# Transposes and shared weights of the last expert layer moved into the attention block before it, blocks without GpSimd's drain, and a bias product in 16-bit pieces

### What does this kernel compute?

```python
def _L1_ffn_ref(x, gate_w, gate_b, w1, b1, w3, b3, w2, b2, ws1, bs1, ws3, bs3, ws2, bs2):
    DIM, INTER, E, TOPK, SHARED_INTER = 256, 256, 8, 2, 512
    xt = x.reshape(-1, D)
    logits = (xt @ gate_w.T + gate_b).astype(jnp.float32)
    scores = jax.nn.softmax(logits, axis=-1)
    top_w, top_i = jax.lax.top_k(scores, TOPK)
    gate_dense = jnp.sum(jax.nn.one_hot(top_i, E) * top_w[..., None], axis=1)

    def expert(w1e, b1e, w3e, b3e, w2e, b2e):
        h = jax.nn.silu(xt @ w1e.T + b1e) * (xt @ w3e.T + b3e)
        return h @ w2e.T + b2e
    outs = jax.vmap(expert)(w1, b1, w3, b3, w2, b2)
    y = jnp.einsum('etd,te->td', outs, gate_dense)
    z = jax.nn.silu(xt @ ws1.T + bs1) * (xt @ ws3.T + bs3) @ ws2.T + bs2
    return (y + z).reshape(Bq, Sq, D)
...
x = _layernorm(x + _L1_xattn_ref(...), axis=-1)
x = _layernorm(x + _L1_ffn_ref(...), axis=-1)
```

### What does the change do?

- Block 0 and block 1 end with `no_gpsimd_drain=True`.
- Block 1 transposes the tiles of sequences 0 to 3 in its turn 11 and those of sequences 4 and 5 behind its last turn; ScalarE copies them to `ZNT_1`. `route_tokens` of the last layer transposes the last two sequences only.
- The router's weights and the three shared weights are loaded in block 1, into space that held the results of the layer before (`LATER_01`).
- Gates and output biases are split on DVE into three bf16 pieces each. The bias product takes 96 rows of bf16 instead of 9 rows of f32; the gates are transposed by a bf16 matmul with the identity.
- Token rows in DRAM (`rows`, `results`) lie in the order (t p) instead of (p t), in all expert layers.

```diff
-    with nc.Block() as block:
+    with nc.Block(no_gpsimd_drain=True) as block:
...
-    token = np.arange(P)[:, None] * NT + np.arange(NT)[None, :] + 1
+    token = np.arange(NT)[None, :] * P + np.arange(P)[:, None] + 1
...
-        rows = g.rows_dram.rearrange("(p t) d -> p t d", t=NT)
+        rows = g.rows_dram.rearrange("(t p) d -> p t d", p=P)
...
+    def pieces_of_bias(dve, step):
+        dve.wait_ge(g.pieces_loaded, 16)
+        step(dve.memset(g.CWS[:], 0.0))
+        for j in range(3):
+            own = slice(ROWS * j, ROWS * (j + 1))
+            for _ in range(j):
+                step(dve.tensor_copy(g.B2L[own, :], g.B2[own, :]))
+                step(dve.tensor_tensor(g.B2[own, :], g.B2[own, :], g.B2L[own, :], ALU.subtract))
+            step(dve.tensor_copy(g.B2S[own, :], g.B2[own, :]))
+
+    def pieces_of_gates(dve, step):
+        for i in range(3):
+            own = slice((E + 1) * i, (E + 1) * (i + 1))
+            last = dve.tensor_copy(g.CWS[:, :, :, own], g.CW[:].unsqueeze(2).broadcast_to([P, NT, 3, E + 1]))
+            if i < 2:
+                step(last)
+                step(dve.tensor_tensor(g.CW[:], g.CW[:], g.CWS[:, :, 0, own], ALU.subtract))
+        last.then_inc(g.gates_ready, 1)
...
-                    last = pe.matmul(R.bank(("o", n, p))[:, D * t:D * (t + 1)], g.CWT[:, at:at + P], g.B2[:], start=False, stop=True)
+                    last = pe.matmul(R.bank(("o", n, p))[:, D * t:D * (t + 1)], g.CWT[:, at:at + P], g.B2S[:], start=False, stop=True)
...
-                        last = pe.transpose(R.bank(("gT", b))[0:E + 1, P * t:P * (t + 1)], g.CW[:, BT * b + t, 0:E + 1], g.IDENT[:])
+                        last = pe.matmul(R.bank(("gT", b))[0:3 * ROWS, P * t:P * (t + 1)], g.CWS[:, BT * b + t, :, :].rearrange("p j k -> p (j k)"), g.IDENTB[:], start=True, stop=True)
...
-            for b in range(BLOCKS):
+            for b in left:
...
-            rows = g.y_dram[NT * P * n:NT * P * (n + 1), :].rearrange("(p t) d -> p t d", t=NT)
-            sp.dma_start(g.places[q][:, n, t:t + end - first, :], rows[:, first:end, :]).then_inc(g.g_loaded[k], 16)
+            at = (NT * n + first) * P
+            sp.dma_start(g.places[q][:, n, t:t + end - first, :], g.y_dram[at:at + (end - first) * P, :].rearrange("(t p) d -> p t d", p=P)).then_inc(g.g_loaded[k], 16)
...
+def transposed_ahead(pe, g, b):
+    R = g.banks
+    pe.wait_ge(g.normed, BT // TPB * (b + 1))
+    for c in range(KC):
+        R.wait_free(pe, ("zT", b, c))
+        for t in range(BT):
+            last = pe.transpose(R.bank(("zT", b, c))[:, P * t:P * (t + 1)], g.X[:, BT * b + t, P * c:P * (c + 1)], g.IDENT[:])
+        R.filled(last, ("zT", b, c))
+
+def copied_ahead(act, g, b):
+    R = g.banks
+    for c in range(KC):
+        R.wait_full(act, ("zT", b, c))
+        R.drained(act.activation(g.ZNT_1[:, c, BT * P * b:BT * P * (b + 1)], R.bank(("zT", b, c)), ACT.Copy), ("zT", b, c))
...
+            sp.wait_ge(g.final_ready, NB)
+            sp.dma_start(g.RW_1[:], dram["router_1"]).then_inc(g.rw_loaded, 16)
+            for t, name in ((g.W1, "ws1"), (g.W3, "ws3"), (g.W2, "ws2")):
+                sp.dma_start(t[:], dram[name]).then_inc(g.shared_loaded, 16)
...
+                if turn == NB + 3:
+                    for b in range(AHEAD_BLOCKS - 1):
+                        transposed_ahead(pe, g, b)
...
+            transposed_ahead(pe, g, AHEAD_BLOCKS - 1)
```

More of the change, by code:

```diff
@@ L1200 @@
 BLOCKS = NT // BT
+AHEAD_BLOCKS = 3
 QUARTERS = 4
@@ L1222, in moe_layer @@
             g.WA, g.WB = ab("WA", [P, E, KC, 2 * FH]), ab("WB", [P, E, FH // P, D])
-        g.RW, g.RWN, g.ROW, g.XS = ab("RW", [P, KC, E]), ab("RWN", [P, KC, ROWS]), ab("ROW", [P, E]), ab("XS", [P, XSLOTS, D])
+        g.RW = ab("RW", [P, KC, E]) if layer == 0 else g.RW_1
+        g.RWN, g.ROW, g.XS = ab("RWN", [P, KC, ROWS]), ab("ROW", [P, E]), ab("XS", [P, XSLOTS, D])
         g.CONST, g.TRIB = ab("CONST", [P, ROUTE_CONST]), ab("TRIB", [P, 2, P], BF16)
@@ L1250, in ab @@
         return scope.enter_context(nc.sbuf_tensor(f"{name}_{g.moe}", shape, dt))
-    g.ZNT = ab("ZNT", [P, KC, NT * P]) if layer else g.NORMED_T
+    g.ZNT = g.ZNT_1 if layer else g.NORMED_T
     if turn:
@@ L1273, in route_buffers @@
     else:
-        g.W1, g.W3, g.W2 = ab("W1", [P, KC * 4 * P]), ab("W3", [P, KC * 4 * P]), ab("W2", [P, 4 * D])
         g.HT = [ab(f"HT{u}", [P, 4, 4 * P]) for u in range(2)]
         g.SL, g.BIAS, g.CW = ab("SL", [P, RING, 4 * P]), ab("BIAS", [P, 2, 4]), ab("CW", [P, NT, E + 1])
-        g.B2, g.CWT = ab("B2", [E + 1, D]), ab("CWT", [E + 1, NT * P])
+        g.B2, g.B2S, g.B2L = ab("B2", [3 * ROWS, D]), ab("B2S", [3 * ROWS, D], BF16), ab("B2L", [3 * ROWS, D], BF16)
+        g.CWS, g.CWT = ab("CWS", [P, NT, 3, ROWS], BF16), ab("CWT", [3 * ROWS, NT * P], BF16)
 def quarter_places(room):
@@ L1319, in route_tokens @@
     FC = 4
-    names = []
-    for b in range(BLOCKS):
+    left = range(AHEAD_BLOCKS if layer == 1 else 0, BLOCKS)
+    names = [("lg",)] if layer == 1 else []
+    for b in left:
         names += [("zT", b, c) for c in range(KC)]
-        if b == 1:
+        if b == 1 and layer == 0:
             names += [("lg",)]
@@ L1357, in logits @@
             for b in blocks:
-                R.wait_drained(pe, ("zT", b, c))
+                if b in left:
+                    R.wait_drained(pe, ("zT", b, c))
                 if b == 0 and c == 0:
@@ L1541, in output @@
                     at = (BT * n + 2 * p + t) * P
-                    last = pe.matmul(R.bank(("o", n, p))[:, D * t:D * (t + 1)], g.CWT[:, at:at + P], g.B2[:], start=False, stop=True)
+                    last = pe.matmul(R.bank(("o", n, p))[:, D * t:D * (t + 1)], g.CWT[:, at:at + P], g.B2S[:], start=False, stop=True)
                 R.filled(last, ("o", n, p))
         pe.wait_ge(g.shared_loaded, 48)
-        pe.wait_ge(g.bias_loaded, 48)
+        pe.wait_ge(g.bias_loaded, 32)
         for n in range(BLOCKS):
@@ L1575, in _ @@
             if first_load:
-                sp.dma_start(g.RW[:], dram[f"router_{layer}"]).then_inc(g.router_loaded, 16)
+                if layer == 0:
+                    sp.dma_start(g.RW[:], dram["router_0"]).then_inc(g.router_loaded, 16)
                 if layer == 1:
@@ L1584, in _ @@
                 sp.dma_start(g.BIAS[:], dram["bshared"]).then_inc(g.bias_loaded, 16)
-                sp.dma_start(g.B2[:], dram["b2"]).then_inc(g.bias_loaded, 16)
-                for t, name in ((g.W1, "ws1"), (g.W3, "ws3"), (g.W2, "ws2")):
-                    sp.dma_start(t[:], dram[name]).then_inc(g.shared_loaded, 16)
+                sp.dma_start(g.B2[:], dram["b2"]).then_inc(g.pieces_loaded, 16)
                 sp.dma_start(g.BCOL[:], dram["b13"]).then_inc(g.bias_loaded, 16)
@@ L1612, in _ @@
             if first_load:
-                pool.wait_ge(g.router_loaded, (4 if layer == 0 else 8) * 16)
+                pool.wait_ge(g.router_loaded, (4 if layer == 0 else 7) * 16)
                 pool.tensor_copy(g.TOKEN[:], token)
@@ L1646, in _ @@
             if layer == 1:
-                act.wait_ge(g.bias_loaded, 48)
+                act.wait_ge(g.bias_loaded, 32)
                 for n in range(BLOCKS):
@@ L1657, in _ @@
                             R.wait_full(act, ("gT", b))
-                            R.drained(act.activation(g.CWT[:, BT * P * b:BT * P * (b + 1)], R.bank(("gT", b))[0:E + 1, :], ACT.Copy), ("gT", b))
+                            R.drained(act.activation(g.CWT[:, BT * P * b:BT * P * (b + 1)], R.bank(("gT", b))[0:3 * ROWS, :], ACT.Copy), ("gT", b))
         @block.vector
@@ L1670, in router_weights @@
             def router_weights():
-                dve.wait_ge(g.router_loaded, (4 if layer == 0 else 8) * 16)
+                dve.wait_ge(g.router_loaded if layer == 0 else g.rw_loaded, (4 if layer == 0 else 1) * 16)
                 if layer == 0:
@@ L1679, in _ @@
                 router_weights()
+                pieces_of_bias(dve, step)
             if layer == 0 and turn == 0:
@@ L1691, in _ @@
                 mean_squares(BLOCKS - 1)
-            dve.wait_ge(g.router_loaded, (4 if layer == 0 else 8) * 16)
+            dve.wait_ge(g.router_loaded, (4 if layer == 0 else 7) * 16)
             R.wait_full(dve, ("lt",))
@@ L1712, in _ @@
                 step(dve.memset(g.CW[:], 1.0))
-                dve.tensor_tensor(g.CW[:, :, 0:E], g.SCORE[:], g.BOTH[:], ALU.mult).then_inc(g.gates_ready, 1)
+                step(dve.tensor_tensor(g.CW[:, :, 0:E], g.SCORE[:], g.BOTH[:], ALU.mult))
+                pieces_of_gates(dve, step)
             places = place_pairs(dve, step)
@@ L2089, in tenants_1 @@
             names += [("xO", b3)]
+        if turn == NB + 3:
+            names += [("zT", b, c) for b in range(AHEAD_BLOCKS - 1) for c in range(KC)]
         if b4 is not None:
@@ L2115, in tenants_1 @@
             names += [("lQ", b3)]
+    names += [("zT", AHEAD_BLOCKS - 1, c) for c in range(KC)]
     return names
+def transposed_ahead(pe, g, b):
```

(24 more changed lines are left out.)

### Where does the old version spend its time?

The page is one execution under the profiler, slowest core; times in us unless marked ns, Lnnn a source line. Parts: engine busy times, 40 slices in busy tenths (PEclk is TensorE's granted clock), DMA queues, the critical chain, the costliest instruction groups (busy, mean ns, idle before and its releaser), DMA issues. The chain is left out here.

```text
span 1444.6 us, 27791 instructions
## 1 busy us (share of the span) xinstructions
PE 1231.0 (85%) x10137; PEld 986.8 (68%) x10138; DVE 801.8 (56%) x1694; ACT 532.3 (37%) x1034; POOL 481.8 (33%) x554
## 2 busy tenths in 40 slices
PE   4769989987499999748999994889999969999990
PEld 3544555554499999627999994667777745579980
DVE  5588888873533333264333334677778844225447
ACT  1446767745322222152222221445443421114440
POOL 2245444533343433114443321111232210027751
PEclk9978999998699999968999997999999989999995
DMA  6000000004611111131311114000000034002225
GB/s 223 23 1 2 1 2 2 2 2 188 252 44 51 47 47 47 55 142 48 122 47 47 47 36 142 1 9 16 9 8 9 1 111 174 0 26 94 91 74 174
DMA packets 34148, 87.34 MB, mean 60 GB/s; under 512 B 7481, under 2 KB 12370, under 8 KB 32786
## 3 DMA queue, kind: packets, MB, share of 16 engines
q1 hardware_dynamic: 19634, 46.70, 9.0%
q0 software_dynamic: 11408, 31.74, 6.7%
q10 hardware_dynamic: 3024, 7.77, 1.4%
HBM read 62.47 MB, written 23.72 MB: 60 GB/s over the span
## 5 line engine op out<-in xcount | busy, mean ns | idle before, releaser
L2037 PE MATMUL psum<-ROWS_T,PLACE_G 128*128 128x128 f32 x3120 | 373.3, 278 | 1.9 <-DVE PLACE_G L1974 1.9
L2037 PEld LDWEIGHTS psum<-ROWS_T,PLACE_G 128*128 128x128 f32 x3120 | 363.6, 194 | 2.6 <-ACT ROWS_T L1921 1.3
L1872 POOL DMA_INDIRECT results<-YS,SIDX x117 | 122.4, 1046 | 273.4 <-ACT YS L1946 262.3
L1984 DVE TENSOR_TENSOR HH<-psum,SLT 128x512 f32<-128x512 f32 x78 | 53.9, 692 | 255.7 <-PE psum L2037 255.7
L1749 POOL DMA_INDIRECT XS<-rows,IDX x117 | 117.8, 1006 | 182.8 <-DVE IDX L1473 104.5
L2049 PE MATMUL psum<-EXPERTS,HH 128*128 x624 | 147.3, 379 | 0.0
L1946 ACT ACTIVATE YS<-psum 128x256 f32<-128x256 f32 x117 | 44.9, 384 | 263.5 <-PE psum L2049 263.5
L437 DVE TENSOR_REDUCE MX<-psum 128x4 f32<-128x1024 f32 (+1 forms) x96 | 112.8, 1218 | 21.7 <-PE psum L261 12.0
L2049 PEld LDWEIGHTS psum<-EXPERTS,HH 128*128 128x128 f32 x624 | 112.8, 190 | 12.2
L1974 DVE COPY PLACE_G<-EXPERTS 128x2048 f32 x78 | 97.3, 1249 | 28.8 <-issue 27.4
L1933 ACT ACTIVATE SLT<-psum 128x512 f32<-128x512 f32 x78 | 46.6, 597 | 87.9 <-PE psum L2037 87.9
(11 more groups left out here) (383 smaller groups left out, 2243.8 us busy)
## 6 DMA issues: line engine op xcount, KB each, us to landing
EXPERTS<-in_wa SPq DMA_DIRECT2D x8, 1024.0 KB, 10.7
EXPERTS<-in_wb SPq DMA_DIRECT2D x8, 512.0 KB, 8.5
rows<-SHARED ACTq DMA_DIRECT2D x8, 512.0 KB, 5.7
WA<-in_wa SPq DMA_DIRECT2D x8, 512.0 KB, 11.0
X<-in_x SPq DMA_DIRECT2D x8, 256.0 KB, 11.2
EXPERTS<-in_ctxT SPq DMA_DIRECT2D x8, 256.0 KB, 2.6
SHARED<-results SPq DMA_DIRECT2D x4, 512.0 KB, 10.0
PLACE_J<-results SPq DMA_DIRECT2D x4, 512.0 KB, 9.5
```

Of the source, the lines that this page charges most:

```text
L1872: pool.indirect_dma_start(g.y_dram, bass.IndirectOffsetOnAxis(ap=g.SIDX[:, j:j + 1], axis=0), g.YS[:, j % XSLOTS, :], None).then_inc(g.y_s ...
L1984: dve.tensor_tensor(g.HH[:, c % 2, :, :].rearrange("p f t -> p (f t)"), H3[c % 2][:, 0:FH], g.SLT[:, c % 2, :, :].rearrange("p f t -> p (f ...
L2037: last = pe.matmul(bank[:, P * f:P * (f + 1)], g.WCUR[:, c % 2, n, FH * half + P * f:FH * half + P * (f + 1)], g.ROWS_T[:, c % 2, n, :], s ...
```

### How long did it take before?

| what | us |
|---|---|
| median of 3 runs | 1448.21 |
| time of the profiled execution | 1446.43 |
| its span | 1444.6 |
| TensorE busy (share of the span) | 1231.0 (85%) |
| DVE busy | 801.8 (56%) |
| ScalarE busy | 532.3 (37%) |
| GpSimd busy | 481.8 (33%) |

### What was predicted before the run?

TensorE's stream was taken to set the end where the change acts, routed tiles waiting behind router and shared expert. Terms 4.5 + 1.5 + 0.5 + 5 - 3 = 8.5 us gave 1439.5 us, range 1431 to 1447.

### What happened to the run time?

The edit saved 1.6% of the run time.

| | before | after |
|---|---|---|
| median, us (runs) | 1448.09 (4: 1442.56 to 1449.34) | 1425.34 (4: 1422.68 to 1427.72) |
| time of the profiled execution | 1446.43 | 1426.26 |
| its span | 1444.6 | 1424.3 |
| TensorE busy | 1231.0 | 1216.7 |

The ratio after to before is 0.9844, with an interval of 0.9825 to 0.9863: 22.75 us less by the medians, 20.3 us less between the two spans. The forecast was 1439.5 us with a range down to 1431. The direction was right, the size was less than half of what came.

What follows compares the result with a forecast made beforehand.

Steps and rivals of the forecast that it cites:

- The step that failed: Bias product of the last layer's shared expert: 16 bits halve its stream, 0.15 us on each of 32 products, 5 us.
- The gap between the blocks: Between block 0 and block 1's successor stages: 3.7 us should shrink without GpSimd's drain; 1.5 us taken.
- The caution: Part of the 3.7 us between the blocks may be the jump itself, so only 1.5 us was taken.
- The transposes and the early weights: Front of the last layer's router stage: six of eight sequences leave, 4.5 us; wait ahead of shared matmuls goes, 0.5 us.
- hide under the shared matmuls: DVE's work on the new pieces: routing begins earlier, so most hides under the first 13.97 us of shared matmuls.
- The 1 KB runs: Loads and stores of several tiles in (t p) order move in shorter runs; 1 us charged three times, 3 us.
- The way to the other side: 1 KB runs cost 3 us or more each and 16-bit pieces stall shared matmuls for a bank: 1453 us; slower 0.07.

### Why was the prediction right on the direction and too small?

The change takes the transposes of six of eight sequences out of the last expert layer, drops GpSimd's drain between blocks, loads the shared weights early, and makes the bias product from 16-bit pieces on 96 rows. Forecast were 8.5 us (1448 to 1439.5). Measured were 22.75 us by the medians and 20.3 us between the spans of the two traces.

**The main cause is the bias product: 11.1 of the 20.3 us.** From the second block of 512 shared tokens to the first expert tile, TensorE works at full clock and but for 1.27 us without a wait in both kernels, and the stretch fell from 85.80 to 74.72 us. With the product put back to 9 rows of f32, all else as changed, the stretch was 85.89 us and the whole kernel 1437.79 us, 0.6% faster than before instead of 1.6%.

**The step that failed** is the term "an estimated 0.15 us on each of 32 products gives 5 us". It came from the time between the first bias instruction and the next weight product, called two products, and from "in 16 bits its stream should halve". That time was put at 0.65 us, and the rows give 1222.53 - 1221.90 = 0.63; for one of two instructions that is 0.32 us, one and a half times the 0.21 us of a weight instruction and not "about twice". The two instructions are one f32 product, so there are 16 and not 32; as the price was shared out over both, this alone changed nothing in the sum. Three things are wrong in it:

- The type saves more than half. With 96 rows in both types, a product took 0.43 us in f32 (period 2.16 us, less 1.73 us for the weight products) and 0.11 us in 16 bits: a quarter, not a half. This is worth 5.2 us in the stretch. The Trainium skill's page "FP8 and Floating Point Precision", section "TensorE Precision Notes", counts four passes for true FP32; 0.43 to 0.11 us agrees with it. So the 5 us were about right for the type alone, but by luck: half of a price of 0.65 us, which held a part of what the 9 rows cost, is nearly the same as three quarters of the 0.43 us that f32 costs with 96 rows.
- The 9 rows had a price of their own, which was nowhere in the sum. A 9-row product between 128-row ones took 0.82 us in f32 and 0.41 us in 16 bits of the period, a 96-row one 0.43 and 0.11 us. The weight load in front of a 9-row operand shows 0.33 us of idle time with "issue" as its releaser, and 96 rows show none. Ninety-six rows were worth 6.0 us at f32 and 4.5 us at 16 bits.
- A part of that price lay outside the 0.65 us that were read, in the idle time in front of the product. The period of 2.55 us had it: less the eight weight instructions (1.73 us) it leaves 0.82 us, not 0.65.

The Trainium skill's page "TensorEngine Tiling (Array Packing)", section "Key Properties", says that changing the tiling mode drains TensorE. The idle time before each 9-row operand fits it; no run here shows that it is the mode. The Trainium skill's page "TensorE: Matmul & The Clock Gate", section "Why this matters for your kernels", gives a single matmul on 32 rows the same time as one on 128. The matmul's own row agrees (0.28 us with 9 rows, 0.27 with 96, in 16 bits), but among 128-row products the 9-row product added 0.30 to 0.39 us more to the period than the 96-row one, which that rule leaves out.

**The gap between the blocks** was charged 1.5 of its 3.7 us. All of it but 0.4 us went: with the drain put back at block 1 alone, the gap was 3.69 us again and the second block of 512 shared tokens came 3.3 us later. The caution was that part might be the jump into the next block; the gap of 0.33 us at block 0, drain and all, was in the trace before the change and showed that a jump is short. Why the drain costs 3.3 us in one block and nothing in the other is open; it was not tried.

**The transposes and the early weights** were to give 4.5 and 0.5 us. From block 1's end to the second block of 512 shared tokens 7.95 us went, 3.3 of them the drain's, so 4.7 us: the size was right. Its reason was not quite. With only two sequences transposed ahead the stretch was 22.45 us, with six 22.44, so the last sixteen transposes were worth nothing in these traces. Eight transposes fewer, the early weights, the shorter gate transposes (1.91 to 1.07 us) and the clock's scatter share the 4.7 us; they were not taken apart. What ends the wait now is DVE: its first `HT` (the gated hidden values of the shared expert, whose making frees TensorE's banks) came 18.3 us behind block 1's end in each of five kernels, whatever TensorE did before, and 3.3 us later with the drain. The prediction had the 16-bit pieces hide under the shared matmuls for the most part. They did in the kernel after the change, where TensorE waited under 0.1 us for `HT`; but the chain that they lengthen, with a wait of 3.93 us for the load of the biases and 4.8 us of bias pieces ahead of the routing, now sets when the second block can start at the earliest. That load was not moved in any run.

**The 1 KB runs** were charged 3 us. With the old token order put back the kernel took 1428.39 us, which is not told apart from the change. The stages show a loss of about 1 to 2 us at the first stores and no loss at the loads. The charge should have been near zero, and it is 3 of the 12 us that the forecast lacks of the spans' difference; the bias product is another 6, the drain nearly 2.

**The way to the other side** named a stall of the shared matmuls for a bank while DVE cuts the 16-bit pieces. That stall exists, 0.2 to 1.9 us in four variants of the changed kernel and under 0.1 us in the change itself, but it takes back only a part of what TensorE gained before.

The rest, about 1.3 us of the spans, is within the scatter of single traces. The first 16 expert matmuls took 3.65 us before and 2.02 after; the same row was 2.02 in four variants of the changed kernel and about 3.6 in two, so this part is not the change's.

### What carries over to other kernels?

Read a small product's price from the period of the loop that it stands in, not from its own row: the idle time at the weight loads on either side belongs to it. A bias product of 9 rows in the middle of 128-row products was worth filling to 96 rows even where the type stays f32 (0.39 us a product); with 16-bit pieces in the filled rows it nearly disappears (0.11 us), at the price of 4.8 us of DVE for the bias pieces and 1.9 for the gate pieces. Other row counts were not tried. And when work is moved off TensorE's path, look for the engine that will release it next: here DVE's chain of bias pieces and routing set the limit, and with sixteen of the 24 moved transposes put back the stretch stayed as it was (22.45 against 22.44 us).

### What did the runs show of the hardware that was not expected?

- A product on 9 rows costs more than one on 96 rows: 0.82 against 0.43 us in f32, 0.41 against 0.11 us in 16 bits, between products on 128 rows.
- GpSimd's drain at a block's end cost 3.3 us behind block 1 and nothing behind block 0, in the same program.
- TensorE's granted clock comes back at different moments in the same code: from the first of eight transposes to the first shared matmul it was between 4.55 and 6.72 us in six traces, and 24 transposes at a granted clock of 1.00 took 2.74 us where eight at 0.50 took 1.87 us.
